# The aggregation's lead falls from four tiles to two, VectorE shares the table build, and two small products take another form

### What does this kernel compute?

```python
xn = layernorm(x)
h  = (1 + eps) * xn + segment_sum(xn[src], dst)          # GIN branch
x1 = x + relu(h @ W1 + b1) @ W2 + b2                      # ... and its two products
q, k = elu(xn @ wq + bq) + 1, elu(xn @ wk + bk) + 1       # 8 heads of 32
v = xn @ wv + bv
o = (q @ sum(k^T v)) / (q @ sum(k) + 1e-6)                # linear attention, per head
x1 = x1 + o @ wo + bo
t  = layernorm(x1)
w  = top-2 of softmax(t @ router), renormalised, 8 experts
out = x1 + t + sum_e w[e] * (gelu(t @ w1[e] + b1[e]) @ w2[e] + b2[e])
```

### What does the change do?

The aggregation's lead is counted in tiles: step n sums tile 2n+lead in the early slot and 2n+lead+1 in the late one, with lead 4 in steps 0 to 7, 3 in steps 8 to 15, and 2 from step 16 on; a tile already summed is skipped. The loop is split in three, each with its first steps written out. In the first stage VectorE normalises the last 25 tiles and makes the low halves of the last 9 and of the first weights, which ScalarE and GpSimd did. The normaliser becomes a 128x128 block matrix times q, so that its result is already spread over the head's 32 columns: ScalarE adds epsilon, VectorE takes the reciprocal of 128x512 elements, and a spread and four transposes a step go. The experts' second bias becomes a product of fp32r parts (high and low stacked along the rows) instead of one in fp32.

```diff
+BG = 32
+BR = 2 * BG + NE
 LN_EPS = 1e-5
 NORM_EPS = 1e-6
 LB = 8
 LBATCHES = (TILES - 1) // LB
 LN_GROUPS = [(0, 8), (8, 24), (24, TILES)]
+DVE_NORM = LN_GROUPS[2][0]
+DVE_LOW = 5 * LB
 LN_MOST = max(b - a for a, b in LN_GROUPS)
 MAGIC = 0x5F3759DF
...
-        ORDER = ["trans", "split", "l1 0", "gelu 0", "hot 1 0", "combT", "combcopy", "q", "loadxn", "qexp", "l1 1",
-                 "gelu 1", "bias2", "store", "accbias", "gin1", "l2 0", "norm", "relu", "recip", "l1 2", "add 0",
-                 "gelu 2", "hot 1 1", "l1 3", "gelu 3", "l2 1", "spread", "l1 4", "add 1", "norm2", "qsplit",
-                 "gelu 4", "l2 2", "add 2", "hot 1 2", "agg 1 0", "out", "ln2", "agg 1 1", "l2 3", "add 3",
-                 "hot 0 0", "agg 1 2", "l2 4", "h 1", "tok", "l1 5", "tokT", "gelu 5", "toksplit", "loadxa", "add 4", "l1 6",
-                 "hot 0 1", "hot 0 2", "gelu 6", "agg 0 0", "router", "weigh", "l2 5", "l1 7", "add 5", "agg 0 1",
-                 "l2 6", "agg 0 2", "gelu 7", "add 6", "h 0", "l2 7", "add 7"]
+        ORDER = ["trans", "split", "l1 0", "gelu 0", "hot soon 0", "combT", "combcopy", "q", "loadxa soon", "loadxn", "qexp", "l1 1",
+                 "gelu 1", "bias2", "store", "accbias", "gin1", "l2 0", "norm", "relu", "norm2", "l1 2", "add 0",
+                 "gelu 2", "hot soon 1", "l1 3", "gelu 3", "l2 1", "l1 4", "add 1", "qsplit",
+                 "gelu 4", "l2 2", "add 2", "hot soon 2", "agg soon 0", "out", "ln2", "agg soon 1", "l2 3", "add 3",
+                 "hot late 0", "agg soon 2", "l2 4", "h soon", "tok", "l1 5", "tokT", "gelu 5", "toksplit", "loadxa late", "add 4", "l1 6",
+                 "hot late 1", "hot late 2", "gelu 6", "agg late 0", "router", "weigh", "l2 5", "l1 7", "add 5", "agg late 1",
+                 "l2 6", "agg late 2", "gelu 7", "add 6", "h late", "l2 7", "add 7"]
         STAGE = {"a": ("loadxa", "hot", "agg", "h"), "p": ("loadxn",),
-                 "g": ("trans", "split", "q", "qexp", "gin1", "relu", "norm", "recip", "spread", "norm2", "qsplit",
+                 "g": ("trans", "split", "q", "qexp", "gin1", "relu", "norm", "norm2", "qsplit",
                        "out", "ln2", "tok", "tokT", "toksplit", "router", "weigh"),
                  "m": ("combT", "combcopy", "bias2", "accbias", "l1", "gelu", "l2", "add", "store")}
         STAGE = {key: stage for stage, keys in STAGE.items() for key in keys}
-        AHEAD = {"a": 2, "p": 1, "g": 0, "m": -1}
+        AHEAD = {"p": 1, "g": 0, "m": -1}
+        BESIDE_TILES = 4
         LOOP_FROM = 2
-        BESIDE_STEPS = 2
-        TURNS = (STEPS - 1 - AHEAD["a"] - LOOP_FROM) // 2
-        TAIL_FROM = LOOP_FROM + 2 * TURNS
-
-        def lead(key, arg, n):
-
-            ahead = AHEAD[STAGE[key]]
-            second = key in ("hot", "agg", "h") and arg[0] == "1"
-            if STAGE[key] == "a" and (second or (isinstance(n, int) and n > TAIL_FROM)):
-                ahead -= 1
-            return ahead
+        PHASES = ((8, 4), (16, 3), (STEPS + 1, 2))
+
+        def lead_of(n):
+
+            for stop, tiles in PHASES:
+                if n < stop:
+                    return tiles
+            return PHASES[-1][1]
+
+        def summed_before(n):
+
+            return max([BESIDE_TILES] + [SUPER * m + lead_of(m) + SUPER for m in range(n)])
 
         def main_program(eng, stage_fn):
 
-            def step(n, u):
+            def step(n, u, tiles):
                 for name in ORDER:
                     key, *arg = name.split()
-                    ahead = lead(key, arg, n)
-                    s = n + ahead
-                    if isinstance(n, int) and not (BESIDE_STEPS if STAGE[key] == "a" else 0) <= s < STEPS:
-                        continue
-                    if isinstance(n, int) and n == TAIL_FROM and ahead == AHEAD["a"]:
-                        continue
-                    stage_fn(key, s, [int(n) for n in arg], (u + ahead) % 2)
-
-            for n in range(LOOP_FROM):
-                step(n, n % 2)
-            with eng.Fori(0, TURNS) as turn:
-                for b in range(2):
-                    step(turn * 2 + (LOOP_FROM + b), b)
-            for n in range(TAIL_FROM, STEPS + 1):
-                step(n, n % 2)
+                    if STAGE[key] == "a":
+                        ahead, i = divmod(tiles + (arg[0] == "late"), SUPER)
+                        if key == "loadxa" and i > 0:
+                            continue
+                        tile = SUPER * (n + ahead) + i
+                        if isinstance(n, int) and not summed_before(n) <= tile < TILES:
+                            continue
+                        arg = [i] + arg[1:]
+                    else:
+                        ahead = AHEAD[STAGE[key]]
+                        if isinstance(n, int) and not 0 <= n + ahead < STEPS:
+                            continue
+                    stage_fn(key, n + ahead, [int(a) for a in arg], (u + ahead) % 2)
+
+            n = 0
+            for stop, tiles in PHASES:
+                for m in range(n, n + LOOP_FROM):
+                    step(m, m % 2, tiles)
+                n += LOOP_FROM
+                looped = (min(stop, STEPS - 1 - (tiles + 1) // SUPER) - n) // 2
+                if looped > 0:
+                    with eng.Fori(0, looped) as turn:
+                        for b in range(2):
+                            step(turn * 2 + (n + b), (n + b) % 2, tiles)
+                    n += 2 * looped
+                for m in range(n, stop):
+                    step(m, m % 2, tiles)
+                n = stop
 
...
-            for n, (first, stop) in enumerate(LN_GROUPS):
+            for n, (first, stop) in enumerate(LN_GROUPS[:2]):
                 act.wait_ge(s_lrs, n + 1)
                 for tile in range(first, stop):
                     act.activation(lx[:, tile, :], lx[:, tile, :], ACT.Identity,
                                    bias=lnm[:, tile:tile + 1], scale=lrs[:, tile:tile + 1]).then_inc(s_lxn, 1)
                     if tile > first:
                         table_hi(tile - 1)
-                    if tile == 4 * LB - 2:
-                        weight_hi(0)
                 table_hi(stop - 1)
-            act.wait_ge(s_bias, 160)
+            weight_hi(0)
+            for tile in range(DVE_NORM, TILES):
+                table_hi(tile)
...
-            for tile in range(TILES):
+            for tile in range(DVE_LOW):
                 table_lo(tile)
-                if tile == 4 * LB - 1:
-                    weight_lo(0)
...
-                elif key == "spread":
-
-                    c_nr.wait(act, s, 1)
-                    r, nt = rows(s), tiles_of(s)
-                    act.activation(ex[0:r, 0:nt].rearrange("p t (h c) -> p (t h) c", c=HD),
-                                   rn8[0:r, 0:nt].rearrange("p t k h -> p (t k h)").rearrange("p (h o) -> p h o", o=1).broadcast_to(
-                                       [r, nt * D // HD, HD]), ACT.Copy).then_inc(c_nx.sem, 1)
+                elif key == "norm2":
+
+                    c_n.wait(act, s, 1)
+                    act.activation(tokens(ex, s), tokens(halves(ps_g[1]), s), ACT.Identity, bias=norm_eps[:, 0:1]).then_inc(c_ne.sem, 1)
...
-                        last = pe.transpose(ps_l2[1][0:NE, t * P:t * P + r], comb[0:r, v, t, :], ident[0:r, 0:r])
+                        last = pe.transpose(ps_l2[1][0:BR, t * P:t * P + r], comb[0:r, v, t, 0:BR], ident[0:r, 0:r])
...
-                    r = rows(s)
-                    for t in range(tiles_of(s)):
-                        for k in range(KH):
-                            c = (t * KH + k) * (P // HD)
-                            last = pe.matmul(ps_g[1][0:r, c:c + P // HD], qf[:, k, t * P:t * P + r], ksm[:, k, :],
-                                             start=True, stop=True, skip_group_check=True)
+                    for k in range(KH):
+                        last = pe.matmul(tokens(halves(ps_g[1]), s)[:, k], ksm[:, k, :], tokens(qf, s)[:, k], start=True, stop=True,
+                                         skip_group_check=True)
                     last.then_inc(c_n.sem, 1)
-                elif key == "norm2":
-
-                    c_nx.wait(pe, s, 1)
-                    transposes(ps_g[1], ex, s).then_inc(c_nt.sem, 1)
                 elif key == "out":
...
+            def normalise():
+
+                dve.wait_ge(s_lrs, len(LN_GROUPS))
+                for tile in range(DVE_NORM, TILES):
+                    dve.tensor_scalar(lx[:, tile, :], lx[:, tile, :], lrs[:, tile:tile + 1], lnm[:, tile:tile + 1],
+                                      ALU.mult, ALU.add).then_inc(s_lxnv, 1)
+
+            def weight_lo(n):
+
+                dve.wait_ge(s_whi, PIECES[n + 1])
+                for (lo, whole), (hi, _) in zip(parts(n, 1), parts(n, 0)):
+                    dve.tensor_tensor(lo, whole, hi.bitcast(F32), ALU.subtract).then_inc(s_wlo, 1)
+
+            def table_lows():
+
+                for tile in range(DVE_LOW, TILES):
```

(103 more changed lines are left out.)

### What did one profiled run look like?

How to read it: one execution, slowest core, us unless ns; L and a number is a source line. 1 busy time by engine, 2 the same in 40 slices (tenths; PEclk the granted TensorE clock), 3 DMA queues, 4 the chain that set the end, 5 groups by cost and what they waited for, 6 DMA issues and landing times.

```text
span 1333.7 us, 27164 instructions
## 1 busy us (share of the span) xinstructions
PE 1179.7 (88%) x8447; PEld 1025.8 (77%) x8447; DVE 939.2 (70%) x3249; ACT 707.3 (53%) x1462; POOL 886.0 (66%) x955
## 2 busy tenths in 40 slices
PE   0089985999999899999999999998999989999997
PEld 0077774888888788788888888887888878888887
DVE  7366664678767767776787678776877776787664
ACT  2965562564555356544644554554556544645654
POOL 3867773567777777777777777777777777775000
PEclk9999996899999999989999999998999989999999
DMA  8575642344444444444444444444344444443000
GB/s 256 175 256 167 206 146 64 91 126 121 131 130 136 119 123 137 129 121 129 137 126 122 128 133 121 130 128 131 116 130 138 129 121 130 136 128 102 16 12 12
DMA packets 110000, 169.69 MB, mean 127 GB/s; under 512 B 31465, under 2 KB 81367, under 8 KB 109910
## 3 DMA queue, kind: packets, MB, share of 16 engines
q0 software_dynamic: 42400, 115.71, 29.8%
q10 hardware_dynamic: 32208, 30.35, 7.2%
q1 hardware_dynamic: 35302, 22.70, 5.7%
HBM read 149.49 MB, written 19.20 MB: 126 GB/s over the span
## 4 chain that ended last, share of the span: by engine, by line
POOL 39%; PE 29%; issue 17%; DVE 8%; ACT 5%; DMA 1%; POOLq 0%; ACTq 0%; SPq 0%; DVEq 0%
POOL ring L646 39%; PE bank L959 8%; PE bank L972 7%; PE bank L893 5%; PE bank L926 4%; ACT lx L728 2%; DVE onehot L1281 1%; PE bank L936 1%; PE bank L985 1%; DVE lstat L1243 1%; ACT ring L723 1%; DVE area L1393 1%; DMA ring<-table_scratch,idx_stage 1%; PE bank L1019 1%; PE bank L1084 1%
## 5 line engine op out<-in xcount | busy, mean ns | idle before, releaser
L646 POOL DMA_INDIRECT ring<-table_scratch,idx_stage x882 | 846.5, 960 | 310.3 <-issue 265.5
L972 PE MATMUL bank<-we,wkv 128*128 128x256 f32 (+1 forms) x2352 | 336.5, 293 | 14.0 <-DVE wkv L1352 12.2
L972 PEld LDWEIGHTS bank<-we,wkv 128*128 128x128 f32 (+1 forms) x2352 | 303.4, 193 | 32.4 <-issue 17.3
L959 PE MATMUL bank<-tokT,we 128*128 128x256 f32 (+1 forms) x2400 | 318.5, 284 | 0.0
L959 PEld LDWEIGHTS bank<-tokT,we 128*128 128x128 f32 x2400 | 297.2, 190 | 0.0
L893 PE MATMUL bank<-ring,onehot 128*128 128x512 f16 x882 | 222.8, 392 | 23.8 <-DMA ring<-table_scratch,idx_stage 23.8
L1352 DVE TENSOR_TENSOR wkv<-bank,wkv 128x512 fp32r<-128x512 f32 (+1 forms) x200 | 135.3, 676 | 129.5 <-ACT wkv L792 128.7
L786 ACT ACTIVATE bank<-bank,be 128x256 f32<-128x256 f32 (+1 forms) x400 | 160.3, 439 | 75.4 <-PE bank L959 70.1
L1393 DVE SCALAR_TENSOR_TENSOR area<-bank,comb,area 128x256 f32<-128x256 f32 (+1 forms) x392 | 169.0, 472 | 14.6 <-PE bank L972 12.3
L1281 DVE TENSOR_SCALAR onehot<-iota_h,dst_rel 128x128 f16<-128x128 f16 x882 | 158.4, 278 | 3.6
L893 PEld LDWEIGHTS bank<-ring,onehot 128*128 128x128 f16 x882 | 77.2, 100 | 107.6 <-issue 22.1
(11 more groups left out here) (149 smaller groups left out, 1520.8 us busy)
## 6 DMA issues: line engine op xcount, KB each, us to landing
ring<-table_scratch,idx_stage POOLq DMA_INDIRECT x882
area<-xn_scratch ACTq DMA_DIRECT2D x48, 256.0 KB
table_scratch<-ring SPq DMA_DIRECT2D x12, 512.0 KB, 2.8
xn_scratch<-lx SPq DMA_DIRECT2D x6, 1024.0 KB, 6.5
area<-in_x ACTq DMA_DIRECT2D x24, 256.0 KB
out<-area ACTq DMA_DIRECT2D x24, 256.0 KB
lx<-in_x SPq DMA_DIRECT2D x5, 1024.0 KB, 13.1
stage_w<-in_we ACTq DMA_DIRECT2D x16, 256.0 KB, 3.3
```

The source lines that it names most:

```text
L646: pool.indirect_dma_start(out=ring[:, u, j, :].bitcast(F32), out_offset=None, in_=table_d.bitcast(F32), in_offset=bass.IndirectOffsetOnAxi ...
L959: last = pe.matmul(tokens(halves(bank_), s)[:, half], weight[:, wp, k, half * P:(half + 1) * P], tokens(act_parts[:, ap], s)[:, k], start= ...
L972: last = pe.matmul(halves(bank_)[0:r, t, :], act_parts[:, ap, k, t * P:t * P + r], weight[:, wp, k, :], start=n == 0, stop=n == len(pairs) ...
```

### How long did it take before?

| what | value |
|---|---|
| time, median of 3 runs (lowest, highest) | 1334.61 us (1331.93, 1336.31) |
| the profiled execution's own time, and its span | 1335.39 us, 1333.7 us |
| busy: PE, VectorE, ScalarE, GpSimd | 1179.7, 939.2, 707.3, 886.0 us |
| gathers (L646): count, busy, mean | 882, 846.5 us, 960 ns |
| idle before gathers: in all, for issue, for TensorE's sums | 310.3, 265.5, 38.7 us |
| chain that ended last: GpSimd, PE, issue | 39%, 29%, 17% of the span |
| mean granted clock of TensorE | 0.971 |
| ScalarE's normalising of a tile (L728) and its fp16 copy (L723), start to start | about 0.5 and 0.3 us |
| VectorE's operation on a 128x256 fp32 tile (L1330) | 0.42 us |
| VectorE's reciprocal of 128x16 (L1428), an addition on 128x16 (L1423) | 251, 164 ns |
| multiply of 128x512 on VectorE (L1431) | 677 ns |
| PE, busy: normaliser (L1051, 8 a step), bias (L1019, 4 a step), transposes (L985, 16 a step, 4 of them the spread reciprocals) | 23.3, 27.7, 58.3 us |

### Did it help?

Change in run time: +6.7%.

The changed kernel takes 1429.3 us (median; 1424.9 to 1430.7) against 1335.5 us before: ratio 1.0675, 95% interval 1.0636 to 1.0714. It is 6.8% slower; 1306 us were forecast.

What follows compares the result with a forecast made beforehand. GpSimd's gathers were taken to bound the kernel: their train ends 19 us earlier (8 table, 11 step 0), the shorter tail gives 1301, less 2 for bias and transposes, plus 5 for the reciprocal and 2 for the ring: 1306 us, range 1288 to 1323.

Steps and rivals of the forecast that it cites:

- The reciprocal's length: VectorE's 128x512 reciprocal: about 3 us a step, scaled from a 128x16 one; 5 us charged in the last steps.
- The time to spare: TensorE in the loop: an undisturbed step for two tiles takes 40.7 us, against GpSimd's 45.6 us.
- The rival: All 23 steps: long reciprocal delays VectorE's expert work, TensorE sets the pace two us above 45.6, about 1345 us; slower 0.05.
- The table: First stage: VectorE normalising at about 0.42 us and its low halves bring table, next stage and first gather 8 us earlier.
- Step 0: Tile 4's sum in the early slot ends near 233 instead of 244, so tile 6's gathers start 11 us earlier.
- The drops of the lead: Gathers held by the ring when the lead drops by a tile: 2 us charged.
- the shorter tail: Behind the gathers: step 22's late slot takes tile 47, landing at 1186; 151 - 40.7 plus 4.4 behind it, end at 1301.
- the charges for the reciprocal and the drops: Added to the end time: 5 us for VectorE's reciprocal in the last steps, 2 for gathers held by the ring.
- The bias: Experts' second bias: the lighter bias and the dropped transposes together give back some 2 us.

### Why was the prediction wrong?

**The main cause.** The normaliser's reciprocal over 128x512 elements takes VectorE 3.34 us a step and stands directly in front of the output product, the one that multiplies the GIN branch and the normalised q by their output weights. TensorE waits 96.5 us for it in 25 steps (4.2 us before), and the product behind the wait runs at a lower granted clock, 4.65 us in the mean instead of 2.89. With this reciprocal exchanged for a copy the kernel took 1332.1 us instead of 1429.3; with the new normaliser alone added to the kernel before it took 1429.7 us.

**The reciprocal's length was sized nearly rightly and its place was not.** The prediction scaled a 128x16 reciprocal to about 3 us, and charged 5 us for the last steps and nothing for the loop, because it held that GpSimd sets the pace of the loop and that TensorE has time to spare. That is the step that failed. VectorE works its list in order, and the reciprocal was placed last before the product: in the step traced from 883 to 932.5 us its input lay ready at 892.5 us, it began at 897.9, and TensorE stood still for 3.75 us. Whether an earlier place in VectorE's list would hide it was not tried. From 16 to 512 columns the reciprocal grew by 6.2 ns a column (from 253 to 3342 ns), an addition by 1.0 (from 165 to 681 ns, a sum of 128x512), all without the shorter last step. The Trainium skill's page "VectorE: DVE Perf Modes" (First, the fixed hardware budget) says that the reciprocal is an iterative divide with a repeat count of 8; it gives no time, and the trace shows the factor of 6.

**The time to spare was read from a step that lacked work.** The prediction took 40.7 us for an undisturbed step of TensorE against GpSimd's 45.6 for two tiles. But that step, the one from 1196 to 1237 us, has no sum of a tile in its late slot (before the change the last steps leave one out). A full undisturbed step takes 42.8 us. So the loop had some 3 us to give and not 5. The changed kernel's step from 883 to 932.5 us, one of its longer ones, takes 6.7 us more: 3.7 us up to the output product, which is the wait, 2.4 for the output product at 0.50 of the clock, and 0.7 behind it. In the mean a step grew by 3.6 us, from 44.4 to 47.9: the wait and the slower product cost 5.5 us, and part of it is won back, since TensorE's waits for gathered rows (23.8 us in all before) and four transposes a step (16.5 us in all) are gone.

**The clock was left out.** In the kernel before the granted clock over the output product is 1.00 in every full step but the first, and the product takes 2.89 us; behind the wait it is 0.50 to 0.66, and 0.50, which is 1.2 GHz, over the whole product in five steps, which then takes 5.25 us. In all this costs some 40 us. With the copy it is 1.00 again in 22 of the 24 full steps. So 71 us less on VectorE made the kernel about 95 us faster. The Trainium skill's page "TensorE: Matmul & The Clock Gate" (Part 1: The HAM clock gate) says that an idle array falls back to 1.2 GHz; the trace agrees.

**How the 89 us between the two traces add up.** The distance from the first transpose of expert weights to the last (24 steps) grew from 1064.5 to 1150.0 us; the start of that stretch came 4.0 us later, and what lies behind it is the same 23 us. Of the span's growth from 1333.7 to 1423.1 us the loop has 85.5 and the stages ahead of it 4.0.

**The rival was named, and priced too low.** The prediction said in one sentence that the long reciprocal could let TensorE set the pace of all steps, at 1345 us, and gave a slower kernel a chance of 0.05. The outcome is of that kind, though what waited was the output product and not VectorE's expert work. Its step was about right and its sum was not: it put 2 us above GpSimd's 45.6, so 47.6 us a step, where 47.9 were measured. But 23 such steps from 246 us on, where step 1 began before the change, the short last step of 33 us and the 23 us behind it end near 1400 us.

**The table: forecast 8 us earlier, measured 1 later.** VectorE's normalising of a tile took 0.62 us on the mean instead of the 0.42 of a neighbouring operation. The count of the indices, which VectorE does behind it and for which the index loads and the last stores of the table wait, came at 61.2 us (46.3 before); the table's last high half then waited 8.3 us for a store to free its buffer. The first gather started at 75.8 us (74.9 before), and the first projection of the second stage at 74.2 us (70.3).

**Step 0: forecast 11 us earlier and 19 with the table, measured 7.** The new order takes tile 4's sum in step 0's early slot. In the changed kernel with the old normaliser the gathers of tile 6, which wait for that sum, started at 237.6 us instead of 244.7. They started some 3 us behind the output product of step 0, as forecast, but that product itself ended at 234.2 us instead of 229.1.

**The drops of the lead: forecast 2 us, measured 26.7.** When the lead falls by a tile, TensorE reaches the next tile's sum later, though its rows have landed, and the gather two tiles on waits for its half of the ring: four waits of 6.5 to 6.9 us. With the lead held at four tiles they are gone and the last gather ends 26.7 us earlier. Against a lead held at three tiles this gave back nearly all that the shorter tail brings in the traces: the last gather ends 12.3 us later, and 97 us lie behind it instead of 111 (94 were forecast, before the charges for the reciprocal and the drops; 108 before the change). Without the new normaliser the change takes 1333.1 us, 0.5% less than the kernel before, and not 1306.

**The bias paid nothing that can be seen.** Its product fell from 27.7 to 11.7 us of TensorE, but TensorE now waits 15 to 25 us for VectorE's low part of the weights. The bias was not tried alone.

### What carries over to other kernels?

A loop that one engine paces hides another engine's long instruction only if that instruction has slack where it stands: read the wait that ends last in front of the consumer, and take the spare time from a step that has all of the step's work. An operation that leaves out a spread by working on the spread array multiplies its elements; here 32 times the columns of a reciprocal cost 3.1 us more a step, on the path, and TensorE's lower clock came on top. Shortening a lead while a ring of two buffers is full holds the producer back at each drop (here two waits of 6.5 to 6.9 us), so it has to be paid against the shorter tail.

### What did the hardware show beside this?

VectorE's normalising of 128x256 fp32 with two scalars a row had two lengths. Three windows of its line in the kernel after (duration in ns, min/median/max); GpSimd subtracted from 44.99 to 48.72 and from 49.04 to 59.85 us:

```profile
L1275 DVE TENSOR_SCALAR lx<-lx,lrs,lnm x5: 401/870/874, 45.7 to 48.8; 128x256 f32<-128x256 f32 x5
```

```profile
L1275 DVE TENSOR_SCALAR lx<-lx,lrs,lnm x17: 401/752/755, 48.8 to 59.2; 128x256 f32<-128x256 f32 x17
```

```profile
L1275 DVE TENSOR_SCALAR lx<-lx,lrs,lnm x5: 400/401/753, 59.2 to 60.9; 128x256 f32<-128x256 f32 x5
```

About 400 ns beside an idle GpSimd and 750 to 870 beside its subtractions. The Trainium skill's page "SBUF — State Buffer" (SBUF: two separate sides) says that VectorE and GpSimd share one pair of ports, and that an instruction that takes it holds it for its whole length; these rows agree, though no run here separates it from other causes.
